# Second attention: row-maximum blocks issued one at a time, and filler products in its prologue

### Which function is being tuned?

```python
def _L1_attn_ref(x, Wq, bq, Wk, bk, Wv, bv, Wo, bo):
    ...
    q = _rope(q)
    k = _rope(k)
    scores = jnp.einsum('bhnd,bhmd->bhnm', q, k) / jnp.sqrt(jnp.float32(d))
    weights = jax.nn.softmax(scores, axis=-1)
    inter = jnp.einsum('bhnm,bhmd->bhnd', weights, v)
    inter = inter.transpose(0, 2, 1, 3).reshape(b, n, d)
    return inter @ Wo + bo
```

### What does the change do?

TensorE's program of the second attention alone is edited. A block is issued singly, and waits for its own bank alone; the four blocks of a step stand at its start, between the two score products, after them, and after the value products, ahead of any transpose. Before the first head group's data is awaited, 32 products of the identity matrix by itself are issued into the bank of the outputs, and one more behind each of the 72 blocks of the prologue. Nobody reads them. The order of units, their banks and the programs of the other engines are unchanged.

```diff
@@ -1351,16 +1351,15 @@
 
     @block.tensor
     def _(pe):
-        def chunks(s, hg, c, kind="c"):
-
-            for u in (c, c + 1):
-                if freed(s, (kind, u)) is not None:
-                    pe.wait_ge(unit_read, freed(s, (kind, u)))
-            for u in (c, c + 1):
-                a, k, h = where(u)
-                r = slice(64 * (a % 2), 64 * (a % 2) + PASS)
-                pe.matmul(ps_q[bank(s, (kind, u))][:, :], qa[r, hg, a // 2, k * P:(k + 1) * P],
-                          ka[r, hg, a // 2, h * 512:(h + 1) * 512], start=True, stop=True).then_inc(unit_ready, 1)
+        def chunk(s, hg, c, kind="c"):
+
+            a, k, h = where(c)
+            r = slice(64 * (a % 2), 64 * (a % 2) + PASS)
+            free = freed(s, (kind, c))
+            if free is not None:
+                pe.wait_ge(unit_read, free)
+            pe.matmul(ps_q[bank(s, (kind, c))][:, :], qa[r, hg, a // 2, k * P:(k + 1) * P],
+                      ka[r, hg, a // 2, h * 512:(h + 1) * 512], start=True, stop=True).then_inc(unit_ready, 1)
 
         def turn_m(s, m):
             pe.wait_ge(unit_read, freed(s, ("m", m)))
@@ -1411,32 +1410,33 @@
                 to_come = [u for u in to_come if u[1] == "c"]
             done = 0
 
-            def some(step):
+            def one(step):
 
                 nonlocal done
-                upto = min(done + 2, 4 * step + 4, len(to_come))
-                if done < upto:
+                if done < min(4 * step + 4, len(to_come)):
                     at, kind, c = to_come[done]
                     if (kind, c) == ("n", 0):
                         b, _ = after(i, hg, 2)
                         pe.wait_ge(loaded[at], 16 * LOADS * (b + 1))
-                    chunks(s, at, c, kind)
-                done = max(done, upto)
+                    chunk(s, at, c, kind)
+                    done += 1
 
             for step in range(STEPS):
-                some(step)
+                one(step)
                 if step == 0:
                     pe.wait_ge(m_placed[hg], 16 * G * (i + 1))
                     pe.wait_ge(vg_done, s + 2)
                     if first:
                         pe.wait_ge(filled_k, SPB)
                 scores(s, hg, step, 0)
+                one(step)
                 scores(s, hg, step, 1)
-                some(step)
+                one(step)
                 if step:
                     values(s, hg, step - 1, range(G))
                 elif not first:
                     values(s - 1, hg - 1, STEPS - 1, range(G))
+                one(step)
                 if not last and step in TURN_M:
                     turn_m(s, TURN_M[step])
                 if step == TURN_O0:
@@ -1444,15 +1444,23 @@
                 if step == TURN_O1 and not first:
                     turn_o(s, 1, 2 * s)
 
+        def keep_warm(n):
+
+            for _ in range(n):
+                pe.matmul(ps_o[:, 0:P], ident[:, :], ident[:, :], start=True, stop=True)
+
         pe.wait_ge(consts, 16)
+        keep_warm(32)
         pe.wait_ge(loaded[0], 16 * LOADS)
         for m in range(2):
-            for c in range(32 * m, 32 * m + 32, 2):
-                chunks(-1, 0, c)
+            for c in range(32 * m, 32 * m + 32):
+                chunk(-1, 0, c)
+                keep_warm(1)
             turn_m(-1, m)
         pe.wait_ge(loaded[1], 16 * LOADS)
-        for c in range(0, EARLY, 2):
-            chunks(-1, 1, c, "n")
+        for c in range(EARLY):
+            chunk(-1, 1, c, "n")
+            keep_warm(1)
         def batch(i):
             for hg in range(SPB):
                 turn(i, hg, False)
```

### What did one profiled run look like?

How to read it: one execution, slowest core, us unless ns; L and a number is a source line. 1 busy time by engine, 2 the same in 40 slices (tenths; PEclk the granted TensorE clock), 3 DMA queues, 4 the chain that set the end, 5 groups by cost and what they waited for, 6 DMA issues and landing times. The chain is left out here.

```text
span 2648.8 us, 50588 instructions
## 1 busy us (share of the span) xinstructions
PE 2082.6 (79%) x15076; PEld 1385.9 (52%) x15077; DVE 1760.7 (66%) x4198; ACT 1282.3 (48%) x2668; POOL 987.6 (37%) x1491
## 2 busy tenths in 40 slices
PE   3999999999999999999554498888888888641790
PEld 2787787778777877877432133333233333230450
DVE  3666666667666666666465769999889999163234
ACT  1555555555555555555210056666666666500440
POOL 3766666667666666666433000000000000024006
PEclk9999999999999999999776569999989999755895
DMA  3000000000000000000112212121121100210112
GB/s 115 7 13 11 11 5 11 11 8 8 11 11 5 11 11 11 5 11 11 30 63 82 39 14 28 17 29 23 21 29 19 24 11 1 108 40 27 41 42 64
DMA packets 87885, 68.87 MB, mean 26 GB/s; under 512 B 48752, under 2 KB 75888, under 8 KB 87152
## 3 DMA queue, kind: packets, MB, share of 16 engines
q1 hardware_dynamic: 80128, 60.91, 10.3%
q0 software_dynamic: 2048, 4.20, 0.5%
q10 hardware_dynamic: 5616, 2.56, 0.3%
HBM read 48.07 MB, written 19.04 MB: 25 GB/s over the span
## 5 line engine op out<-in xcount | busy, mean ns | idle before, releaser
L1473 DVE TENSOR_REDUCE cmax<-ps_q 128x1 f32<-128x512 f32 x1024 | 658.6, 686 | 91.6 <-PE ps_q L1362 76.5
L1325 ACT ACTIVATE pT<-ps_t 128x1024 f32<-128x1024 f32 x512 | 495.5, 1021 | 339.7 <-PE ps_t L1379 339.7
L460 ACT ACTIVATE pr<-ps_s,nmax 128x320 f32<-128x320 f32 x512 | 265.1, 523 | 416.1 <-DVE nmax L748 415.1
L1362 PE MATMUL ps_q<-ka,qa 33*128 33x512 f32 x1024 | 276.0, 531 | 162.4 <-DVE cmax L1473 132.6
L1362 PEld LDWEIGHTS ps_q<-ka,qa 33*128 33x128 f32 x1024 | 106.9, 196 | 454.4 <-DVE cmax L1473 417.4
L577 POOL TENSOR_SCALAR pr<-pr,prec 128x320 f32<-128x320 f32 x512 | 314.7, 626 | 0.0
L335 PE MATMUL ps_s<-KT,qT 128*128 (+1 forms) x2048 | 307.9, 277 | 0.0
L1298 POOL COPY vg<-v 128x36 f32<-128x36 f32 (+1 forms) x128 | 20.7, 218 | 746.6 <-PE ps_o L1390 746.3
L335 PEld LDWEIGHTS ps_s<-KT,qT 128*128 128x128 f32 x2048 | 282.9, 193 | 19.5 <-issue 13.0
L1390 PE MATMUL ps_o<-pT,vg 128*32 128x512 f32 x2048 | 286.6, 633 | 0.4 <-ACT pT L1325 0.3
L537 POOL TENSOR_TENSOR spare<-spare 128x1 f32<-128x1 f32 x321 | 104.3, 325 | 419.1 <-DVE prec L753 416.6
(11 more groups left out here) (232 smaller groups left out, 3310.2 us busy)
## 6 DMA issues: line engine op xcount, KB each, us to landing
gV<-gk_dram SPq DMA_DIRECT2D x66, 128.0 KB, 2.9
parts_dram<-part SPq DMA_DIRECT2D x16, 512.0 KB, 3.1
qa<-parts_dram SPq DMA_DIRECT2D x128, 64.0 KB
ka<-parts_dram SPq DMA_DIRECT2D x128, 64.0 KB
w<-in_w SPq DMA_DIRECT2D x2, 2048.0 KB, 10.5
xg<-xs_dram SPq DMA_DIRECT2D x40, 64.0 KB, 1.7
xs_dram<-zeros SPq DMA_DIRECT2D x39, 64.0 KB, 2.1
ys_dram<-yo ACTq DMA_DIRECT2D x39, 64.0 KB, 1.6
```

The costliest lines, as they stand in the source:

```text
L460: e = act.activation(pr[:, p % 2, a * KEYS:(a + 1) * KEYS], ps_s[p % 2][:, a, 0:KEYS], ACT.Exp, bias=nmax[:, p % 2, a:a + 1], scale=1.0, a ...
L1325: act.activation(pT[:, step % 2, 2 * k:2 * k + 2, :], ps_t[k][:, :, :], ACT.Exp, scale=SCALE1).then_inc(t_exp, 1)
L1362: pe.matmul(ps_q[bank(s, (kind, u))][:, :], qa[r, hg, a // 2, k * P:(k + 1) * P], ka[r, hg, a // 2, h * 512:(h + 1) * 512], start=True, st ...
L1473: dve.tensor_reduce(cmax[:, a, k, h:h + 1], ps_q[bank(s, (kind, c))][:, :], AX.X, ALU.max, negate=True).then_inc(unit_read, 1)
```

### How fast was the old version?

| | before |
|---|---|
| time, median of 3 runs | 2684.69 us (2653.23 to 2707.74) |
| profiled execution, its own time | 2650.63 us |
| span of the trace | 2648.8 us |
| TensorE (PE) busy | 2082.6 us, 79% |
| VectorE (DVE) busy | 1760.7 us, 66% |
| ScalarE (ACT) busy | 1282.3 us, 48% |
| row maxima, L1473 DVE x1024 | 658.6 us, 686 ns each |
| blocks for them, L1362 PE x1024 | 276.0 us, 531 ns each |
| exponentials, L1325 ACT x512 | 495.5 us, 1021 ns each |

### What was predicted before the run?

VectorE's back-to-back maxima were taken to pace the second attention. Savings of 27 us (steady loop), 9 (prologue) and 9 (first head group) made 45 us off a time between 2653 and 2685, giving 2624 us, range 2588 to 2662.

### What happened to the run time?

The edit cost 4.3% of the run time.

| | before | after |
|---|---|---|
| time, median of 4 runs each | 2668.96 us (2649.75 to 2707.74) | 2798.82 us (2764.64 to 2954.43) |
| ratio after / before | | 1.043, 95% interval 1.022 to 1.064 |
| profiled execution, its own time | 2650.63 us | 2954.43 us |
| mean granted clock of the profiled execution | 0.905 | 0.776 |

The ratio compares the runs counted as fast alone (2788.26 and 2764.64 us after, and all but the 2707.74 us before), so it is a little smaller than the ratio of the two medians.

A forecast was written before the change was run, and what follows sets the result against it.

The forecast's parts named there:

- a gain of 27 us for VectorE: Second attention's steady loop: VectorE waits less for TensorE, about 1.7 of 3.1 us saved in each of 16 head groups.
- The way I named to a slower kernel: Fillers hold the prologue at 0.50 (plus 6 us), single waits add 1 us per head group: about 2700 us; slower, chance 0.04.
- 10 us from 72 blocks: Prologue: single blocks with three banks let VectorE go at 0.68 us, 0.14 less for each block.
- the forecast's two gains, 9 and 27 us: Single blocks in the prologue, 9 us in the sum, and fewer VectorE waits in the steady loop, 27 us.
- I priced one at 0.33 us: Prologue at low clock: a filler costs 0.33 us, so with a block of 0.40 it passes at 0.73 to 0.80.
- the term of 9 us for a faster first head group: Loop's first head group: 12 us to save if fillers lift the clock, given 3 in 4, so worth 9 us.

### Why was the prediction wrong?

**The main cause was missed.** The forecast was 2624 us, 1.7% faster, and the kernel took 2798.8 us against 2669.0 us, ratio 1.043 (1.022 to 1.064). TensorE's granted clock is at 0.50, its lower level of 1.2 GHz, when the loop begins, before and after the change. It came back at output transposes only, and there much less often once a block of 33 rows stood between the value products and the transposes. With blocks issued singly and no fillers the kernel took 2908.3 us; with the fourth block of each step moved ahead of the value products it took 2609.0 us. With the block in between in just the two steps of 16 that have output transposes it took 2881.9 us; with those two alone unbroken, 2626.7 us. In the profiled execution of the changed kernel the low clock lasted 870 us of the loop, at 71.45 us a head group in place of 46.00.

**The step that failed.** The forecast put the fourth block of a step between the value products and a transpose and counted that, with the wait for one bank in place of two, as a gain of 27 us for VectorE. It gave the move no price on TensorE's clock: it let the loop's clock be what it was before, or better. That same move is what kept the clock down, 870 us in the profiled execution in place of the 65 us before it. The trace before had the clue: the loop ran 49 us at 0.50 with TensorE 98% busy, and the clock rose just behind the first output transposes. I read these 49 us as a cost to be saved and did not ask what ended them. The way I named to a slower kernel had the clock stay down in the prologue, at a price of 6 us, and not in the loop.

**The gain in the steady loop: near in size, wrong in kind.** I expected VectorE to lose fewer waits for TensorE, 1.7 us a head group, 27 us in all. At full clock a head group went from 48.3 to 46.0 us in the loop's last quarter. In the loop's middle the profiled execution of the changed kernel never had the full clock; the one with single blocks and no fillers, which has the same loop, took 46.5 us there against 47.1 us before. An estimate from these for 8 head groups of either sort is 1.4 us a head group and 23 us in all. But the waits are not what shrank. In one head group of the last quarter VectorE waited 3.3 us for blocks in 14 waits, where it had waited 3.0 us in 12; only the 0.7 us ahead of the two reciprocals are gone. In the middle, in the kernel without fillers, the waits for blocks rose from 1.3 to 3.6 us. What else fell is VectorE's own busy time, from 43.5 to 42.2 us a head group, and why it fell stays open. TensorE was busy 44.3 us of the 46.0, where it had been 40.2 of 48.3: single blocks took most of its slack.

**Single blocks in the prologue: right, too small.** I expected 10 us from 72 blocks that no longer go in pairs. Without fillers the prologue went from 63.2 to 47.5 us, 15.7 us less. (The working gave 10 us for this term, and the sum used 9.) With the fourth block ahead of the value products everywhere a head group took 45.6 to 45.9 us at full clock, by the same estimate 31 us less in all, and the whole kernel took 2609.0 us against 2658.3 us, ratio 0.983: 49 us less, where these two terms make 47. So the forecast's two gains, 9 and 27 us, were there to be had, in the order that kept value products and output transposes together.

**The fillers: wrong in size and in effect.** I priced one at 0.33 us by the output transposes, which are a different product: a filler of two instructions takes 0.73 us at the low clock, behind a block that then holds TensorE for another 0.72 us. The prologue took 106.5 us, 43 us more than before and 59 us more than without fillers, and the clock stayed at 0.50 through all of it, where I gave it 3 in 4 to rise, so the term of 9 us for a faster first head group came to nothing. The kernel before with fillers added was 1.8% slower (1.011 to 1.025). The 32 first ones alone left the prologue at 47.5 us and the time at 2829.1 us, in the spread of the kernel without any, so they did not bring the loop its clock.

**The sum, for the profiled executions** (2952.6 less 2648.8 us of span, 304 us): prologue 43 us more, low clock in the loop about 310 us less the 21 us or so that the kernel before loses to its own 65 us of it, and some 23 us gained by the faster head groups. That gives 309 us, 5 us over the measured difference. The 21 and the 23 us are estimates.

**What stays open.** Why one block in between delays the rise isn't shown. By their shapes the value products and transposes use 128 rows and a block 33, but no run changed the rows of a block or put anything else in its place. Nor is it shown what decides at which of many sets of transposes the clock rises: the same loop needed 24 sets once and 6 another time. Whether the fillers change how soon the loop's clock comes back can't be told from four runs each: 2798.8 us with all fillers, 2829.1 us with the 32, 2908.3 us with none, ranges overlapping.

### What carries over to other kernels?

Before moving work on TensorE, look up where its granted clock falls and rises and what runs there, and keep the order that stands ahead of its rises. Don't count on a busy TensorE alone to bring the clock up: here it was 99% busy for 870 us at 0.50. A filler has to be priced at the clock and beside the neighbours that it will have, and a change of order is best timed several times, as a kernel that finds its clock by luck spreads: 2758 to 2969 us with single blocks and no fillers, against 2646 to 2687 us before.

### What did the runs show of the hardware?

- TensorE stayed at a granted clock of 0.50 for 870 us while its rows show it 863.77 us busy. The Trainium skill, in "TensorE: Matmul & The Clock Gate", Part 1, says that the gate starts throttled and that sustained activity releases it, and it lists two states, 1.2 and 2.4 GHz. The two levels agree with the trace: the windows within a stretch show 0.50 or 1.00, and a value between them stands only where a window holds a change. Busy time as the rows count it did not release the clock in these 870 us, and the measurement decides.
- In six of the eight profiled executions the full clock was lost once in mid-loop, at a gap of 2.5 to 3.0 us in which TensorE waited for nothing that the profile shows (issue). The other two were at 0.50 at that place and show only 0.5 us of issue there. Before:

```profile
1920.40 0.51 PE L1362 MATMUL ps_q<-ka,qa 33*128 33x512 f32 x2 [2.99 <-issue]
```

  The kernel before then needed 14 us to get the clock back, the one with single blocks and no fillers 229 us.
- The 32 fillers back to back, 8.96 us on all 128 rows, did raise the clock, which was 1.00 from 1445 to 1450 us of the trace after; before the ten idle microseconds behind them were over it was 0.50 again. Fillers that alternated with blocks of 33 rows never raised it in 107 us.
- Two blocks in a row, on rows 0 to 32 and 64 to 96, hold TensorE for 0.72 us together at the low clock, as long as one of them alone ahead of a filler.
